# The final norm of a batch moved into the iterations of the last head

## The diff under test

The block `last_norm` is gone. In the last head, from its iteration of batch 2 on, each engine's program has a part `norm(b - 2)` after the body of iteration b: VectorE takes mean and variance, GpSimd forms the factor and the shift, ScalarE applies them to `acc` in place, and the store follows. The last two batches are normalised after the last outputs. The small tiles for it (`stats`, `mv`, `ve`, `rstd`, `shift`) are for one batch instead of eight. The loop over heads is split so that the last head stands by itself.

```diff
-        def heads(eng, body, last_outputs):
-
-
-            with eng.Fori(0, FH // 2) as hh:
+        def heads(eng, body, last_outputs, norm=None):
+
+
+            def head(parity, h, first):
+                body(parity, 1 - parity, h, 0, B - 1, first)
+                with eng.Fori(1, B) as b:
+                    body(parity, parity, h, b, b - 1, first + b)
+
+            with eng.Fori(0, FH // 2 - 1) as hh:
                 for parity in range(2):
-                    h = hh * 2 + parity
-                    first = hh * (2 * B) + parity * B
-                    body(parity, 1 - parity, h, 0, B - 1, first)
-                    with eng.Fori(1, B) as b:
-                        body(parity, parity, h, b, b - 1, first + b)
+                    head(parity, hh * 2 + parity, hh * (2 * B) + parity * B)
+            head(0, FH - 2, (FH - 2) * B)
+            first = (FH - 1) * B
+            body(1, 0, FH - 1, 0, B - 1, first)
+            body(1, 1, FH - 1, 1, 0, first + 1)
+            with eng.Fori(2, B) as b:
+                body(1, 1, FH - 1, b, b - 1, first + b)
+                if norm is not None:
+                    norm(b - 2)
             last_outputs(FH * B)
+            if norm is not None:
+                norm(B - 2)
+                norm(B - 1)
+
+        def b_is_first(b):
+            return isinstance(b, int) and b == 0
+
+        def batch_of(tile, batch):
+            return tile[:, batch] if isinstance(batch, int) else tile[:, bass.ds(batch, 1)].rearrange("p o t d -> p (o t) d")
...
+            def next_x(h, b):
+                sp.wait_ge(chunk_ps, h * (B * CHUNKS) + b * CHUNKS + value_chunk(NT - 1, VCH - 1) + 1)
+                sp.dma_start(xhl[:].rearrange("p a k t -> p (a k t)").bitcast(F32),
+                             dram["xs"][bass.ds((b + 1) % B, 1)].rearrange("o p n -> p (o n)")).then_inc(x_loaded, 16)
+
+            def store(batch):
+                sp.wait_ge(out_ready, batch + 2)
+                dst = dram["out"][batch] if isinstance(batch, int) else dram["out"][bass.ds(batch, 1)].rearrange("o n d -> (o n) d")
+                sp.dma_start(dst.rearrange("(t p) d -> p t d", p=P), batch_of(acc, batch)).then_inc(out_stored, 16)
+
+            with sp.Fori(0, FH - 1) as h:
 
                 sp.wait_ge(w_split, h * B + 1)
-                sp.dma_start(stage[:], dram["wf"][bass.ds((h + 1) % FH, 1)].rearrange("o p n -> p (o n)")).then_inc(w_loaded, 16)
+                sp.dma_start(stage[:], dram["wf"][bass.ds(h + 1, 1)].rearrange("o p n -> p (o n)")).then_inc(w_loaded, 16)
                 with sp.Fori(0, B) as b:
-
-                    sp.wait_ge(chunk_ps, h * (B * CHUNKS) + b * CHUNKS + value_chunk(NT - 1, VCH - 1) + 1)
-                    sp.dma_start(xhl[:].rearrange("p a k t -> p (a k t)").bitcast(F32),
-                                 dram["xs"][bass.ds((b + 1) % B, 1)].rearrange("o p n -> p (o n)")).then_inc(x_loaded, 16)
+                    next_x(h, b)
+            sp.wait_ge(w_split, (FH - 1) * B + 1)
+            sp.dma_start(stage[:], dram["wf"][0]).then_inc(w_loaded, 16)
+            with sp.Fori(0, 2) as b:
+                next_x(FH - 1, b)
+            with sp.Fori(2, B) as b:
+                next_x(FH - 1, b)
+                store(b - 2)
+            store(B - 2)
+            store(B - 1)
...
+            def norm(batch):
+                pool.wait_ge(var_ready, batch + 2)
+                pool.wait_ge(out_ready, batch + 1)
+                g.tensor_tensor(out=ve[:], in0=mv[:, :, 1], in1=eps[:], op=ALU.add).then_inc(norm_step, 1)
+                pool.wait_ge(norm_step, batch * 3 + 1)
+                g.tensor_tensor(out=rstd[:], in0=ve[:], in1=mhalf[:], op=ALU.pow).then_inc(norm_step, 1)
+                pool.wait_ge(norm_step, batch * 3 + 2)
+                g.tensor_tensor(out=shift[:], in0=mv[:, :, 0], in1=rstd[:], op=ALU.mult).then_inc(norm_step, 1)
+                pool.wait_ge(norm_step, batch * 3 + 3)
+                g.tensor_tensor(out=shift[:], in0=zero[:], in1=shift[:], op=ALU.subtract).then_inc(rstd_ready, 1)
...
-            heads(pool, iteration, lambda i: outputs(B - 1, i, last=True))
+            heads(pool, iteration, lambda i: outputs(B - 1, i, last=True), norm)
...
+            def norm(batch):
+                act.wait_ge(rstd_ready, batch + 2)
+                for t in range(NT):
+                    tile = batch_of(acc, batch)[:, t, :]
+                    last = a.activation(tile, tile, ACT.Identity, bias=shift[:, t:t + 1], scale=rstd[:, t:t + 1])
+                last.then_inc(out_ready, 1)
+
+            heads(act, iteration, last_outputs, norm)
...
+            def norm(batch):
+                dve.wait_ge(added, ((FH - 1) * B + 2 + batch + 1) * (NT * ADDS))
+                dve.wait_ge(var_ready, batch + 1)
+                for t in range(NT):
+                    last = v.bn_stats(out=stats[:, t, :], in_=batch_of(acc, batch)[:, t, :])
+                last.then_inc(stats_ready, 1)
+                dve.wait_ge(rstd_ready, batch + 1)
+                dve.wait_ge(stats_ready, batch + 1)
+                v.memset(pad[:], 0.0)
+                for t in range(NT):
+                    last = v.bn_aggr(out=mv[:, t, :], in_=stats[:, t, :])
+                last.then_inc(var_ready, 1)
+
+            heads(dve, iteration, last_outputs, norm)
...
-def last_norm(nc, dram, kept):
...
-            last_norm(nc, dram, kept)
```

More of the change, by code:

```diff
@@ L943, in routed_heads @@
         ident = sb("identB", [P, P])
+        stats = sb("statsC", [P, NT, 6])
+        mv = sb("mvC", [P, NT, 2])
+        ve = sb("veC", [P, NT])
+        rstd = sb("rstdC", [P, NT])
+        shift = sb("shiftC", [P, NT])
+        mhalf = sb("mhalfC", [P, NT])
+        eps = sb("epsC", [P, NT])
+        zero = sb("zeroC", [P, NT])
+        pad = sb("padC", [P, 1])
         ps = ctx.enter_context(nc.psum_tensor("psB", [P, 8, BANK], F32))
@@ L988, in routed_heads @@
         dve_step = sem("dve_stepB")
+        stats_ready = sem("stats_readyC")
+        var_ready = sem("var_readyC")
+        norm_const = sem("norm_constC")
+        norm_step = sem("norm_stepC")
+        rstd_ready = sem("rstd_readyC")
+        out_ready = sem("out_readyC")
+        out_stored = sem("out_storedC")
         DVE_STEPS = 2
@@ L1046, in _ @@
             sp.wait_ge(first_split, len(FIRST))
-            with sp.Fori(0, FH) as h:
+            def next_x(h, b):
[7 more added lines that the diff above has]
+            with sp.Fori(0, FH - 1) as h:
                 sp.wait_ge(w_split, h * B + 1)
-                sp.dma_start(stage[:], dram["wf"][bass.ds((h + 1) % FH, 1)].rearrange("o p n -> p (o n)")).then_inc(w_loaded, 16)
+                sp.dma_start(stage[:], dram["wf"][bass.ds(h + 1, 1)].rearrange("o p n -> p (o n)")).then_inc(w_loaded, 16)
                 with sp.Fori(0, B) as b:
-                    sp.wait_ge(chunk_ps, h * (B * CHUNKS) + b * CHUNKS + value_chunk(NT - 1, VCH - 1) + 1)
-                    sp.dma_start(xhl[:].rearrange("p a k t -> p (a k t)").bitcast(F32),
-                                 dram["xs"][bass.ds((b + 1) % B, 1)].rearrange("o p n -> p (o n)")).then_inc(x_loaded, 16)
+                    next_x(h, b)
[8 more added lines that the diff above has]
+            store(B - 1)
             sp.wait_ge(x_loaded, 16 * (FH * B + 1))
             sp.wait_ge(w_loaded, 16 * (FH + 1))
+            sp.wait_ge(out_stored, 16 * B)
         @block.gpsimd
@@ L1065, in _ @@
             g.memset(whl[1][:, :, 2 * QW + VW:].bitcast(F32), 0.0).then_inc(zeroed, 1)
-            pool.wait_ge(acc_loaded, 16 * B)
+            g.memset(mhalf[:], -0.5).then_inc(norm_const, 1)
+            g.memset(eps[:], LN_EPS).then_inc(norm_const, 1)
+            g.memset(zero[:], 0.0).then_inc(norm_const, 1)
+            pool.wait_ge(norm_const, 3)
+            pool.sem_inc(rstd_ready, 1)
+            pool.sem_inc(out_ready, 1)
+            pool.sem_inc(var_ready, 1)
+            pool.wait_ge(acc_loaded, 16 * B)
+            def norm(batch):
[8 more added lines that the diff above has]
+                g.tensor_tensor(out=shift[:], in0=zero[:], in1=shift[:], op=ALU.subtract).then_inc(rstd_ready, 1)
             def outputs(batch, i, last=False):
@@ L1088, in iteration @@
                 pool.wait_ge(w_loaded, h * 16 + 32)
-                if isinstance(b, int):
+                if b_is_first(b):
                     outputs(previous, i)
-                cols = slice(0, SLICE) if isinstance(b, int) else bass.ds(b * SLICE, SLICE)
+                cols = slice(b * SLICE, (b + 1) * SLICE) if isinstance(b, int) else bass.ds(b * SLICE, SLICE)
                 hi = whl[1 - parity][:, 0, cols]
@@ L1097, in iteration @@
                                 op=ALU.subtract).then_inc(w_split, 1)
-                if not isinstance(b, int):
+                if not b_is_first(b):
                     outputs(previous, i)
-            heads(pool, iteration, lambda i: outputs(B - 1, i, last=True))
```

(7 more changed lines are left out.)

## The computation

```python
def _layernorm(x, axis=-1, eps=1e-05):
    m = jnp.mean(x, axis=axis, keepdims=True)
    v = jnp.var(x, axis=axis, keepdims=True)
    return (x - m) / jnp.sqrt(v + eps)
...
    q = jnp.einsum('bsd,hpd->bhsp', x, q_w.reshape(H, P, D))
    k = jnp.einsum('bsd,hpd->bhsp', x, k_w.reshape(H, P, D))
    xv = jnp.einsum('bsd,hedp->bshep', x, v_w.reshape(H, E, D, P))
    v = jnp.einsum('bshep,bshe->bhsp', xv, gate_v)
    att = jax.nn.softmax(jnp.einsum('bhqp,bhkp->bhqk', q, k) * SCALE, axis=-1)
    ctx = jnp.einsum('bhqk,bhkp->bqhp', att, v)
    weighted = ctx[:, :, :, None, :] * gate_o[..., None]
    out = jnp.einsum('bshep,hepd->bsd', weighted, o_w.reshape(H, E, P, D))
...
    x = _layernorm(x + _L1_ffn_ref(x, ...), axis=-1)
```

## Where the time went without the edit

| | |
|---|---|
| median of three runs | 3675.51 us |
| profiled execution: time | 3678.5 us |
| profiled execution: span | 3676.7 us |
| TensorE matmul busy | 3279.1 us (89%) |
| VectorE busy | 2841.5 us (77%) |
| ScalarE busy | 1608.4 us (44%) |
| GpSimd busy | 1407.7 us (38%) |
| mean granted TensorE clock | 0.944 |

### Profiler output for the unedited kernel

The page is one execution under the profiler, slowest core; times in us unless marked ns, Lnnn a source line. Parts: engine busy times, 40 slices in busy tenths (PEclk is TensorE's granted clock), DMA queues, the critical chain, the costliest instruction groups (busy, mean ns, idle before and its releaser), DMA issues. The chain is left out here.

```text
span 3676.7 us, 64884 instructions
## 1 busy us (share of the span) xinstructions
PE 3279.1 (89%) x17650; PEld 2562.2 (70%) x17650; DVE 2841.5 (77%) x7072; ACT 1608.4 (44%) x3725; POOL 1407.7 (38%) x1721
## 2 busy tenths in 40 slices
PE   7787878787878787599999999999999999999996
PEld 4454545555545554488888888888888888888885
DVE  6666666666666666588888888888888888888887
ACT  4343444443444444344444444444444444444444
POOL 3030302020212121155555555555555555554555
PEclk9898989897989898799999999999999999999998
DMA  1000000000000000210110100100100101001001
GB/s 48 1 24 1 24 1 24 1 24 1 24 1 24 1 19 1 96 65 27 56 35 34 60 34 29 54 34 34 61 34 33 50 34 60 34 34 60 23 34 69
DMA packets 26052, 120.08 MB, mean 33 GB/s; under 512 B 3088, under 2 KB 12176, under 8 KB 15248
## 3 DMA queue, kind: packets, MB, share of 16 engines
q1 hardware_dynamic: 25872, 117.92, 8.7%
HBM read 101.13 MB, written 16.78 MB: 32 GB/s over the span
## 5 line engine op out<-in xcount | busy, mean ns | idle before, releaser
L1309 PE MATMUL psB<-whl,cT 128*128 128x512 f32 x3120 | 775.8, 397 | 1.9 <-DVE cT L1256 0.9
L1309 PE MATMUL psB<-whl,xhlB 128*128 128x512 f32 x3072 | 745.3, 391 | 1.3 <-DVE part L1188 1.2
L1309 PEld LDWEIGHTS psB<-whl,cT 128*128 128x128 f32 x3120 | 579.4, 188 | 139.8 <-DVE vacc L1192 4.4
L1309 PEld LDWEIGHTS psB<-whl,xhlB 128*128 128x128 f32 x3072 | 574.3, 188 | 132.3 <-DVE part L1188 7.5
L1120 ACT ACTIVATE weighted<-psB,go 128x256 f32<-128x256 f32 x1040 | 430.6, 469 | 375.9 <-PE psB L1309 370.7
L1074 POOL TENSOR_TENSOR total<-weighted 128x256 f32<-128x256 f32 x260 | 192.0, 739 | 849.8 <-ACT weighted L1120 821.3
L1192 DVE SCALAR_TENSOR_TENSOR vacc<-psB,gs,vacc 128x128 f32<-128x128 f32 x1536 | 435.6, 343 | 41.6 <-PE psB L1309 41.2
L1074 POOL TENSOR_TENSOR total<-total,weighted 128x256 f32<-128x256 f32 x520 | 402.3, 774 | 69.9 <-ACT weighted L1120 38.6
L347 POOL TENSOR_TENSOR ve<-mv,eps 128x4 f32<-128x4 f32 x32 | 8.3, 259 | 906.9 <-DVE mv L524 906.9
L404 ACT ACTIVATE probs<-psA,nmax 128x128 f32<-128x128 f32 (+3 forms) x512 | 274.0, 535 | 165.5 <-DVE nmax L573 161.7
L762 PE MATMUL psA<-kT,alone 128*128 128x256 f32 (+2 forms) x1024 | 288.5, 373 | 7.4 <-DVE vaug L561 7.4
(11 more groups left out here) (178 smaller groups left out, 5906.6 us busy)
## 6 DMA issues: line engine op xcount, KB each, us to landing
xhlB<-routed_input SPq DMA_DIRECT2D x65, 1024.0 KB, 4.8
stage<-in_wf SPq DMA_DIRECT2D x8, 2304.0 KB, 9.4
routed_input<-xhl SPq DMA_DIRECT2D x8, 1024.0 KB, 4.4
x_in<-in_x SPq DMA_DIRECT2D x8, 512.0 KB, 3.6
routed_residual<-x SPq DMA_DIRECT2D x8, 512.0 KB, 4.5
acc<-routed_residual SPq DMA_DIRECT2D x8, 512.0 KB, 12.3
out<-acc SPq DMA_DIRECT2D x8, 512.0 KB, 2.9
stage<-in_wf SPq DMA_DIRECT2D x2, 1024.0 KB, 8.0
```

The source lines that it names most:

```text
L1309: last = mm(out, stationary(s), moving(m), start=(k == 0), stop=(k == n - 1))
```

## Forecast, written ahead of the run

The prediction took TensorE to set the pace in the last head. It summed 22.5 us for five boundaries plus 5 at the sixth minus 12 saved at the end: 15.5 us longer, 3691 us, range 3679 to 3703.

## Timing with the edit

The edit hardly moved the run time (+0.47%).

| | before | after |
|---|---|---|
| median of the runs compared | 3675.01 us (3672.41 to 3681.48) | 3693.97 us (3691.18 to 3694.87) |
| span of the profiled execution | 3676.7 us | 3692.8 us |
| mean granted TensorE clock | 0.944 | 0.944 |

The ratio is 1.0047, with a 95% interval of 1.0034 to 1.0060: the kernel became slower, by about 17 us (the two medians lie 19 us apart).

The account below looks back on a forecast made before the run.

Parts of the forecast that it names:

- What bounds the stage: In the last head TensorE sets the pace: over 100 us it has no idle time, VectorE still has 13.
- The saving at the end: Behind GpSimd's last addition, 23.3 us shrink to an estimated 11.3 with two batches left to normalise: 12 us saved.
- The five boundaries: Between last-head iterations, ScalarE's activations wait for GpSimd and VectorE, delaying query and key rounding: 4.5 us each, 22.5 in all.
- VectorE's key rest: At each boundary it starts at C+8.8 instead of C+4.0 us, C being the end of the last context product.
- The last boundary: The sixth boundary holds up the last outputs, whose chain over GpSimd has no slack: 5 us more.
- The way to the other side: TensorE recovers the stall or VectorE's lead is larger; only 5 us remain against 12 saved: 3668.5 us; chance of faster 0.08.

## Review

### Why the prediction was right

**The main cause.** The kernel became slower (3693.97 us against 3675.01) because ScalarE, at each of six boundaries (five between iterations of the last head, one ahead of the last outputs), stood about 5 us until GpSimd had made a batch's shift for the norm from statistics of that same moment, with the rounding of the next query and key queued behind it. Those roundings feed VectorE, VectorE empties the ring of four PSUM banks into which TensorE writes, and TensorE had too little slack: each of the five boundaries grew by 5.82 us. With ScalarE's four activations put off by one batch, at the same place and with the same work, the iterations grew by 0.9 us instead, and the kernel took 3669.69 us, 0.9981 times the time before. That makes the wait the cause, and not ScalarE's two microseconds of work. VectorE's work on the statistics, which that run kept at the boundary, can account for no more than the 0.9 us. Nor was it the stores: with ScalarE's activations in the middle of the next iteration and the stores 0.6 us behind the loads, a boundary cost 0.9 us too.

**What bounds the stage: right.** I had read that TensorE had no idle time there and VectorE had, from a stretch that lies for the most part in the seventh head. The last head is the same: from 3500 to 3600 us TensorE was busy all of the 100 us and VectorE 85.88. After the change TensorE lost 11 of 100 us in that stretch.

**The saving at the end: right.** I forecast that of 23.3 us behind the last addition 11.3 would be left, 12 saved. It was 11.48 us left, 11.86 saved. My sentence that seven of eight batches leave the end was a slip: six do, and two stay, as the sum itself had it.

**The five boundaries: right mechanism, somewhat short, and near in part by luck.** I forecast 4.5 us each, 22.5 in all, along the chain statistics, GpSimd, ScalarE, query and key, ring. Measured were 5.82 each, 29.1 in all. Two sizes within the chain were off and nearly cancelled. VectorE's key rest came 5.31 us later where I had 4.8, since I had put the end of the last context product 0.4 us too early. And TensorE had about 1.7 us to spare at the first chunk that it waited for (5.31 less the wait of 3.61), where I had 0.35; it lost 1 us more in the chunks right behind. With idle TensorE filled by 15 matmuls whose result nothing reads, a boundary cost 4.65 us. The other 1.17 us came from matmuls at half the granted clock (0.50) behind each pause, a term that my sum did not have.

**The last boundary: right.** I forecast that the last outputs, a chain over GpSimd without slack, would be 5 us later; it was 4.7.

**What the sum left out in the other direction.** The profiled execution after was 5.9 us ahead when the boundaries began: 4.5 us of it before the routed block, in steps that are the same, and 1.4 us within it. That is why 29.1 + 4.7 - 11.9 = 21.9 us show as 16.1 in the spans; from the first load of the routed block to the end the difference is 20.6. The medians lie 19 us apart, and I had said 15.5. That the forecast of 3691 us fell within 3 us of the measured time is thus luck in part: by the terms as they were measured the sum is 21.9 us.

**The way to the other side.** I named as its condition that TensorE makes up the stall within the iteration, or that VectorE's lead is larger than I read. The lead was larger at the first chunk, 1.7 us instead of 0.35, but far from enough, and nothing was made up: the 3.6 us stayed lost. The saving at the end was real, though, and once the wait was gone about half of it stayed: with ScalarE's activations in the middle of the next iteration each boundary cost 0.9 us, 4.7 in all, the last outputs came 1.2 us later, and the kernel took 3668.42 us, 0.9982 of the time before.

### What to carry to other kernels

When work from the end is folded into a loop, look not only for engines with idle time but at what stands behind each piece in its engine's order: a chain over three engines that is started and finished at the same seam (here statistics, factors, application) holds up everything queued behind its last link. Let a link use what the link before it made one iteration earlier; here that, done for the last link alone, turned 0.5% slower into 0.2% faster, with the same work. And count a pause of TensorE at more than its length if the granted clock falls in the matmuls behind it.

### What the runs showed of the hardware

Behind each pause of 3.6 us TensorE's granted clock was at 0.50, 1.2 GHz, for a while, where it had been 1.00 (2.4 GHz) until then. How much of the work behind it ran so differed from boundary to boundary: at the first the three stretches from 3475 to 3481 us were all at 0.50 and the iteration took 39.0 us; behind another wait, ended at 3590, the stretch from 3594 was at 1.00 again, and the iterations of the later boundaries took 37.7 to 38.1 us. With the pause filled by matmuls whose result nothing reads, the clock stayed at 1.00 and the five iterations took 36.92 to 36.98 us: the slow clock had cost 2.05 us at the first boundary and 0.8 to 1.2 at the others. The Trainium skill says in "TensorE: Matmul & The Clock Gate", section "What's actually happening", that the throttled state is the default and that activity releases it; the rows agree, with 0.50 behind the pause and 1.00 once TensorE was busy again.

Another small thing: the sixth head took 260.18 us from its first load to that of the next head (2877.82 to 3138.00) before the change, and 258.38 us (2874.20 to 3132.58) after it. The change also took the last two heads out of the loop over pairs of heads, and this is a place where that loop turned before. In the kernel before, the second and fourth heads, which end at the other two turns, took 260.14 and 259.57 us, and the third, fifth and seventh, with no turn behind them, 258.64 to 258.82. So a turn of this loop seems to cost 0.8 to 1.5 us against its neighbours. That the turn is the cause is my reading; it wasn't tried by itself.
